# Second edge stage of a two-layer graph network: one GpSimd wait taken out ahead of the fourth gather

### What does this kernel compute?

```python
# second layer's message passing; N = 6250, MUL = 64, 106250 edges
y0 = x0 @ lin1_w0 * a * inv_mul                    # node rows (256 wide), made in the stage before
y1 = jnp.einsum('nuc,uv->nvc', x1, lin1_w1) * a[:, :, None] * inv_mul
h = jax.nn.silu(edge_scalars @ fc_w1 * (1.0 / math.sqrt(NES))) * SILU_NORM
w = h @ fc_w2 * (1.0 / math.sqrt(FCN))             # four 64-wide weights of each edge
xg0 = y0[edge_src]                                 # the gather
xg1 = y1[edge_src]
...
mids = jnp.concatenate([mid0, mid1, mid2.reshape(-1, 3 * MUL), mid3.reshape(-1, 3 * MUL)], axis=1)
agg = jax.ops.segment_sum(mids, edge_dst, num_segments=n)
```

### Which lines change?

One wait of GpSimd and the no-operation behind it go, once in each of the 139 groups. Everything else stays, the order of the gathers and the other waits too.

```diff
                             if lo >= 1:
                                 for i in ((j,) if j < 3 else range(3, T1) if j == 3 else ()):
                                     hold(pool, s_row[i], 16 * g)
-                            if j == 3:
-                                hold(pool, s_row[1], 16 * (g + 1))
                             nc.gpsimd.indirect_dma_start(
```

### What does the profiler show before the change?

The page is one execution under the profiler, slowest core; times in us unless marked ns, Lnnn a source line. Parts: engine busy times, 40 slices in busy tenths (PEclk is TensorE's granted clock), DMA queues, the critical chain, the costliest instruction groups (busy, mean ns, idle before and its releaser), DMA issues. The chain is left out here.

```text
span 3362.4 us, 78378 instructions
## 1 busy us (share of the span) xinstructions
PE 2831.2 (84%) x21943; PEld 2152.3 (64%) x21943; DVE 2285.4 (68%) x6670; ACT 1479.4 (44%) x4815; POOL 1828.5 (54%) x1962
## 2 busy tenths in 40 slices
PE   6677778787878788799988999899999998889399
PEld 4566666666666666688874555555555555568387
DVE  5577777777777777576665777667677776768522
ACT  5333333333333156333324665556565566248122
POOL 3577777777777611011115666666666666632254
PEclk9788988888888899899998999999999999899599
DMA  6544444444444466422223333333333334347221
GB/s 189 165 113 111 116 113 113 112 116 113 112 111 124 122 172 189 116 85 88 80 69 116 104 102 101 103 101 104 102 105 101 103 101 116 98 121 205 61 51 47
DMA packets 239082, 375.72 MB, mean 112 GB/s; under 512 B 88190, under 2 KB 145606, under 8 KB 238762
## 3 DMA queue, kind: packets, MB, share of 16 engines
q0 software_dynamic: 89712, 230.26, 25.1%
q1 hardware_dynamic: 147482, 140.83, 14.9%
q10 hardware_dynamic: 1696, 2.62, 0.2%
HBM read 310.75 MB, written 62.84 MB: 111 GB/s over the span
## 5 line engine op out<-in xcount | busy, mean ns | idle before, releaser
L593 POOL DMA_INDIRECT e_rows<-tab,e_ix x750 | 711.2, 948 | 232.0 <-issue 227.8
L2023 POOL DMA_INDIRECT e_rows<-tab,e_ix x660 | 625.5, 948 | 321.6 <-issue 169.5
L1019 PE MATMUL e_pU<-e_ohp,e_rows 128*128 128x128 f32 x3340 | 516.8, 322 | 5.2 <-DVE e_ohp L867 5.2
L1019 PEld LDWEIGHTS e_pU<-e_ohp,e_rows 128*128 128x128 f32 x3340 | 480.9, 231 | 23.3 <-DVE e_ohp L867 5.6
L2200 DVE TENSOR_TENSOR e_msg<-e_pW,e_rows 128x384 f32<-128x384 f32 x834 | 422.1, 548 | 0.0
L2254 PE MATMUL e_pW<-e_w,e_hT 64*128 64x256 f32 x1668 | 329.1, 447 | 97.5 <-DVE e_msg L2200 93.6
L2268 PE MATMUL e_pU<-e_msg,e_oh 128*32 128x128 f32 (+1 forms) x6672 | 393.1, 322 | 18.0 <-DVE sum L2156 17.2
L2198 DVE TENSOR_TENSOR e_msg<-e_pW,e_rows 128x256 f32<-128x256 f32 x417 | 175.7, 421 | 295.7 <-DMA e_rows<-tab,e_ix 156.6
L2268 PEld LDWEIGHTS e_pU<-e_msg,e_oh 128*32 128x32 f32 x6672 | 256.0, 116 | 152.2 <-issue 101.7
L702 ACT COPY e_ohT<-e_pT 64x640 bf16<-64x640 bf16 x167 | 114.6, 686 | 528.9 <-PE e_pT L1000 506.9
L1000 PE MATMUL e_pT<-e_identB,e_oh 128*64 128x128 bf16 x835 | 84.6, 239 | 230.1 <-DVE e_oh L494 199.3
(11 more groups left out here) (460 smaller groups left out, 5691.3 us busy)
## 6 DMA issues: line engine op xcount, KB each, us to landing
e_rows<-tab,e_ix POOLq DMA_INDIRECT x1410
xnT<-f_xnT SPq DMA_DIRECT2D x25, 250.0 KB, 3.3
e_xk<-xnT SPq DMA_DIRECT2D x25, 250.0 KB
xnT<-b_xT SPq DMA_DIRECT2D x25, 250.0 KB, 3.0
m_xnT<-xnT SPq DMA_DIRECT2D x25, 250.0 KB
xnT<-m_xT SPq DMA_DIRECT2D x25, 250.0 KB, 2.7
ffn_norm<-xnT SPq DMA_DIRECT2D x25, 250.0 KB
tab<-f_hrow SPq DMA_DIRECT2D x25, 227.5 KB
```

The lines of the kernel that those rows point to most:

```text
L593: nc.gpsimd.indirect_dma_start(out=rows[:, s, j, :], out_offset=None, in_=env["tab0"], in_offset=bass.IndirectOffsetOnAxis(ap=at[:, j:j + ...
L1019: nc.tensor.matmul(pU[:, s % 2, 2 * W * k:2 * W * (k + 1)], rows[:, s, j, 128 * k:128 * k + 128], ohp[:, s % 3, j, 2 * k:2 * k + 2, :], st ...
L2023: nc.gpsimd.indirect_dma_start(out=rows[:, r % PER, j, :], out_offset=None, in_=env["tab1"], in_offset=bass.IndirectOffsetOnAxis(ap=at[:, ...
```

### What were the times without the change?

| | |
|---|---|
| time, median of 3 | 3363.23 us (3359.81 to 3365.62) |
| span of the profiled execution | 3362.4 us |
| first and last gather of the second edge stage | 1773.9 and 2973.3 us |
| busy over the whole span: TensorE, VectorE, GpSimd, ScalarE | 84%, 68%, 54%, 44% |
| mean granted TensorE clock, share of full speed | 0.912 |

### What happened to the run time?

Run time went down by 3.0%.

The changed kernel takes 3261.84 us (median of 4 runs, 3259.18 to 3266.11), the kernel before 3362.86 us (4 runs). The ratio is 0.9702, with a 95% interval of 0.9688 to 0.9715: 101 us, or 3.0%, faster. The profiled execution took 3266.11 us, with a span of 3264.4 us.

What follows compares the result with a forecast made beforehand. GpSimd's gathers were taken to bound the second edge stage at 8.61 us a group, with TensorE next at about 7.90; 0.71 us x 139 groups = 99 us, so 3363 - 99 is about 3265 us, between 3230 and 3305.

Steps and rivals of the forecast that it cites:

- the gathers set the pace: Second edge stage: GpSimd's gathers set the pace, 8.61 us for a group of six.
- two signs: Second edge stage: GpSimd waited only twice, 0.6 us, for buffers VectorE had yet to free; VectorE waited 205.8 us for rows.
- removing the wait would not hand the stop to the landing waits that stay: Second edge stage: the youngest gather still waited for, of the group before, was issued four gathers earlier and should have landed.
- the way to a slower kernel: Crowded gathers land later, remaining landing waits take over, VectorE waits 0.1 us a group more: about 3377 us; slower, chance 0.04.
- GpSimd alone could go down to 7.55 us a group: Second edge stage: at the first edge stage's 1.26 us a gather, GpSimd alone gives back 1.06 us a group, 147 us.
- TensorE would stop it first: Second edge stage: TensorE, busy 7.90 us of each group, stops the period's fall from 8.61 us at about this.
- The size, 0.71 us in each group, 99 us: Second edge stage: the period falls from 8.61 to about 7.90 us, 0.71 us over 139 groups, 99 us.
- gaps between TensorE and VectorE would cancel against matmuls that stretch while they wait: Second edge stage: remaining gaps cancel against stretched matmuls and the last 14 groups' missing key and value products; no size given.

### Why was the prediction right?

The main cause of the measured 3.0% is this: once in each of the 139 groups GpSimd stood still until a gather issued only two gathers earlier had landed, about 1.0 us beyond its usual gap of 0.30 us, and GpSimd's gathers were what the rest of the stage waited for. Of this 1.0 us the stage got back 0.72 us a group, from 8.68 to 7.96 us, because TensorE then set the pace. With the wait left in its place but pointed at a landing that was long in, the kernel took 3259.51 us, as fast as with the wait removed (3261.84); pointed at a gather one issue younger, it took 3546.25 us, 189 us more than the kernel before. So the delay that was waited for is the cost, not the instruction.

- **That the gathers set the pace.** Held. It was read from two signs: GpSimd almost never waited for a free buffer (0.6 us in all), so it never got ahead, and VectorE waited 206 us for rows. With half of the key and value products taken off TensorE the kernel before kept its period, 8.69 us against 8.68, so TensorE's 92% was no limit then.
- **That removing the wait would not hand the stop to the landing waits that stay.** Held: GpSimd's landing waits fell from 192.8 to 6.5 us, and these are 21 gaps of the ordinary 0.3 us. The youngest gather still waited for was issued four issues, 5.0 us, earlier. With it falls the way to a slower kernel, that crowded gathers would land later and bring the stop back.
- **That GpSimd alone could go down to 7.55 us a group, and that TensorE would stop it first.** Held. After the change VectorE's wait for TensorE's weights rose from 78 to 185 us and GpSimd stopped at its ring ahead of 36 groups, for 42.9 us. With half of the key and value products left out, the changed kernel fell by another 47 us to a period of 7.61 us. GpSimd then ran practically without a stop at 7.51 us a group, so its part of the forecast, 7.55, held too. That GpSimd was the limit by then is not shown, as VectorE waited 145.0 us for TensorE's weights and 9.4 us for rows.
- **The size, 0.71 us in each group, 99 us.** Measured: 98.5 us in the stage, 101 us in the medians, which is 8.68 - 7.96 = 0.72 us a group over the whole stage. In the 600 us from which the forecast took its numbers it was less: by the starts of VectorE's one comparison for each group the period fell from 8.63 to 7.97 us, 0.66 us, or 91 us over 138 periods. Ahead of that stretch and behind it a group gained 0.78 and 0.80 us, and this made up for the difference. That the total came out to within a microsecond or two is in part luck.
- **That gaps between TensorE and VectorE would cancel against matmuls that stretch while they wait.** This was assumed, not derived. In the same stretch it came out nearly: TensorE's busy time fell from 91.8% of 8.63 = 7.92 us to 96.5% of 7.97 = 7.69 us a group, 0.23 us, and 0.28 us of gaps a group are left. The matmuls that make the weights went from 443 to 430 ns and the larger ones that sum the messages from 422 to 407 ns, both in lines that wait for VectorE; the key and value products stayed at 599 ns. So the 0.23 us looks like less stretching: the granted clock, 0.97 of full speed in this stretch instead of 0.95, left no mark on these products. The last 13 periods, in groups without key and value products, went from 8.64 to 7.66 us, 0.98 us against the 0.66 of the middle; the forecast had allowed for these groups without a number.

### What carries over to other kernels?

A wait on the landing of a transfer that was issued a moment ago puts what is left of its landing delay into the issuing engine's loop; if that engine feeds the others, point the wait at an older transfer, one that is in by then, and the wait is free. (Here VectorE's own waits for the landings keep the rows safe.) Whether the feeder is the limit shows in two rows together: a ring of five groups that is never full, and a user that waits for what the feeder brings, 206 us here; then the feeder is behind, however busy the engine it feeds looks. The first sign alone is not enough: with half of the key and value products left out of the changed kernel the ring never stopped GpSimd either, but VectorE waited for rows only 9.4 us. The next limit gives the size of the gain: take the busiest other engine's time for each unit of work, not the whole wait that is removed, count units at the engine that uses the data, since the one that feeds it may be gaining a lead, and look at the ends of the stage too, which here gained more than its middle.

### What did the runs show of the hardware?

- A gather of 128 rows of 1 KB took GpSimd 0.95 us to issue with 0.30 us to the next, 1.25 us, and this pace was kept through 834 gathers with landing waits of 6.9 us in all, nearly all of them the ordinary gap (half of the key and value products left out of the changed kernel). Before the change the fourth gather started 2307.87 - 2305.39 = 2.48 us after the end of the second, 2.2 us without the usual gap: that is what a landing takes beyond its issue. The DMA engines were busy only 37% of that stretch, which speaks for a delay rather than a lack of bandwidth.
- The Trainium skill, "DMA: Bandwidth & Descriptors", section "Anatomy of one DMA — SWDGE (gpsimd) path", gives a DMA issued by GpSimd a fixed part of about 2.0 us and a part that grows by bytes / 436e3; for 131,072 bytes that is an estimate of 2.3 us. Counted from the end of the issue, the trace's 2.2 us agrees with it; counted from the start of the gather it is 0.94 + 2.2 = 3.1 us, 0.8 us more.
- With the wait put on a gather one issue younger, the gap ahead of the fourth gather was 2.57 us by median, and 3.0 to 4.0 us in 22 groups, in 21 of which SyncE had issued a load of 250 KB 0.5 to 1.1 us ahead of the gather that was waited for. The delay thus seems to grow when another transfer is just ahead; this is read from a coincidence in the trace and was not tested.
- A wait that is already met, with the no-operation behind it, cost nothing measurable in 138 groups: the median gap ahead of the fourth gather was 0.30 us, and the kernel took 3259.51 us against 3261.84 us without the wait.
- Before the change TensorE was busy 92% of the stage, and with half of the key and value products left out, 44 us less work in 600 us, nothing was gained. After it TensorE was busy 96.5%, and the same cut gave 47 us. The two busy shares lie close together; the ring (GpSimd stopped at it 36 times after the change and practically never before, 0.6 us) and VectorE's wait for rows (206 us before, 15.5 us after) told the two apart.
